# Moving a residual addition from VectorE to GpSimd, with row-tiled mask matmuls and layer-norm statistics taken 16 tiles ahead, in a gated cross-attention kernel

## What was changed

- The residual of tile t-2: VectorE's one operation on PSUM becomes a scaled copy on ScalarE (`attn`) and an addition on GpSimd. On VectorE the second norm's statistics move from behind the first MAX8 round to behind four replacements.
- First norm: statistics of tiles 0 to 15 are taken in the set-up slots (8 to 15 in slot t = -1), of tile t+16 in slot t; the inverse deviations are computed in groups with buffers for all 32 tiles.
- The mask matmuls use 32 rows each, in three row groups, instead of 128 rows; the block-diagonal keys are packed in 10 head columns per batch instead of 16.
- x loads wait only for the fourth load before, and loads 2 to 7 are issued ahead of the FFN weights.
- Order: GpSimd does the new state after the norms' deviations (it was first in the slot), and the old part ahead of the minimum's subtraction; ScalarE does the transposed y ahead of the last gate's evacuation; TensorE's first gate is split in two pieces around two groups of transposes.

```diff
 GpSimd
+            def first_deviations(n, lo, hi):
+                pool.wait_ge(ln1_var, hi)
+                nc.gpsimd.tensor_scalar(ve1[:, lo:hi], mv1[:, lo:hi, 1], EPS, None, ALU.add).then_inc(ln1_eps, 1)
+                pool.wait_ge(ln1_eps, n + 1)
+                nc.gpsimd.tensor_tensor(rs1[:, lo:hi], ve1[:, lo:hi], minus_half[:].broadcast_to([P, hi - lo]),
+                                        ALU.pow).then_inc(rs1_in, 1)
+                pool.wait_ge(rs1_in, n + 1)
+                nc.gpsimd.tensor_tensor(nm1[:, lo:hi], mv1[:, lo:hi, 0], rs1[:, lo:hi], ALU.mult).then_inc(ln1_nm, 1)
+                pool.wait_ge(ln1_nm, n + 1)
+                nc.gpsimd.tensor_scalar(nm1[:, lo:hi], nm1[:, lo:hi], -1.0, None, ALU.mult).then_inc(rstd1, 1)
+
+            def residual(s):
+                at_least(pool, biased, s + 1)
+                at_least(pool, attn_in, s + 1)
+                nc.gpsimd.tensor_tensor(xres[:, s], xres[:, s], attn[:], ALU.add).then_inc(x2_in, 1)
+
             def slot(i, u):
                 t = 2 * i + u
-                k = i - 3
-                if u == 0 and there(k, IT):
-                    new_state(k)
+                if there(t - 2):
+                    residual(t - 2)
                 if u == 0 and there(i - 2, IT):
...
                                             ).then_inc(yTl_in, 1)
-                if there(t + 4):
-                    inverse_deviation(t + 4, mv1, ve1, rs1, nm1, ln1_var, ln1_eps, rs1_in, rstd1, xhat_in)
                 if there(t - 2):
                     inverse_deviation(t - 2, mv2, ve2, rs2, nm2, ln2_var, ln2_eps, rs2_in, rstd2, yhat_in)
+                for n, (lo, hi) in enumerate(LN1_GROUPS):
+                    if t == max(n - 4, lo - AHEAD + 1):
+                        first_deviations(n, lo, hi)
+                if u == 0 and there(i - 3, IT):
+                    new_state(i - 3)
+                if u == 1 and there(i - 2, IT):
+                    old_part_of(i - 2)
                 if there(t + 1):
...
                 if u == 0 and there(i - 1, IT):
                     state_low(i - 1)
-                if u == 1 and there(i - 2, IT):
-                    old_part_of(i - 2)
 VectorE
                     largest(top1, u, range(FIRST_HEADS))
-                if there(t - 2):
-                    s = t - 2
-
-                    at_least(dve, biased, s + 1)
-                    at_least(dve, attn_ps, s + 1)
-                    nc.vector.scalar_tensor_tensor(xres[:, bass.ds(s, 1), :],
-                                                   o_ps[:, D:2 * D].rearrange("p (o d) -> p o d", o=1),
-                                                   tg[:, 0:1], xres[:, bass.ds(s, 1), :], ALU.mult, ALU.add
-                                                   ).then_inc(x2_in, 1)
                 if there(t):
                     largest(top1, u, range(FIRST_HEADS, H)).then_inc(top1_in, 1)
+                if there(t):
+                    hold(dve, held, top1_in, t + 1)
+                    take_out(neg, top1, u, range(BEFORE_STATS))
                 if there(t - 2):
                     s = t - 2
                     hold(dve, held, x2_in, s + 1)
                     hold(dve, held, rstd2, s)
                     nc.vector.bn_stats(st2[:], xres[:, bass.ds(s, 1), :]).then_inc(ln2_stat, 1)
                 if there(t):
-                    hold(dve, held, top1_in, t + 1)
-                    take_out(neg, top1, u, range(H - FIRST_HEADS))
+                    take_out(neg, top1, u, range(BEFORE_STATS, BEFORE_STATS + 3))
                 if there(t - 2):
                     hold(dve, held, ln2_stat, t - 1)
                     nc.vector.bn_aggr(mv2[:], st2[:]).then_inc(ln2_var, 1)
                 if there(t):
-                    take_out(neg, top1, u, range(H - FIRST_HEADS, H)).then_inc(left_in, 1)
+                    take_out(neg, top1, u, range(BEFORE_STATS + 3, H)).then_inc(left_in, 1)
...
-                if u == 1 and slot_is(i, -1):
+                if t == -1:
+                    for s in range(8, 16):
+                        spread(s)
+                        variance(s)
                     set_up_values(range(3, KC))
...
-                if there(t + 5):
-                    s = t + 5
-
-                    hold(dve, held, x_in, 16 * (i + 3 + u))
-                    hold(dve, held, rstd1, s)
-                    nc.vector.bn_stats(st1[:], xres[:, bass.ds(s, 1), :]).then_inc(ln1_stat, 1)
+                if AHEAD <= t + AHEAD < T:
+                    spread(t + AHEAD)
...
-                if there(t + 5):
-                    hold(dve, held, ln1_stat, t + 6)
-                    nc.vector.bn_aggr(mv1[:], st1[:]).then_inc(ln1_var, 1)
+                if AHEAD <= t + AHEAD < T:
+                    variance(t + AHEAD)
+                for s in {-5: (0,), -4: (1,), -3: (2, 3), -2: (4, 5, 6, 7)}.get(t, ()):
+                    spread(s)
+                    variance(s)
 ScalarE
+                if there(t - 2):
+                    s = t - 2
+                    at_least(act, x2_in, s)
+                    at_least(act, attn_ps, s + 1)
+                    nc.scalar.activation(attn[:], o_ps[:, D:2 * D], ACT.Copy, scale=tg[:, 0:1]).then_inc(attn_in, 1)
                 if there(t - 1):
                     s, v = t - 1, 1 - u
 
                     at_least(act, kept_in, s + 1)
                     nc.scalar.activation(kept[:, v], kept[:, v], ACT.Abs).then_inc(mag_in, 1)
 TensorE
-                    mm(s_ps[:, a, 0:n * NK], first_row[:],
-                       mbias[:, bass.ds((i + 1) // IB, 1), :].broadcast_to([P, n, NK]), start=True, stop=True)
+                    r = slice(ROW_TILE * a, ROW_TILE * (a + 1))
+                    mm(s_ps[:, a, 0:n * NK], first_row[r],
+                       mbias[r, bass.ds((i + 1) // IB, 1), :].broadcast_to([ROW_TILE, n, NK]), start=True, stop=True)
```

More of the change, by code:

```diff
@@ L46 @@
 HB = 6
-SCORE_TILES = ((0, P, 1, 2, 4, 2, 0), (0, 64, 0, 0, 4, 0, 0), (64, P, 0, 4, 4, 1, 0), (0, 64, 1, 0, 2, 0, 4), (64, P, 1, 6, 2, 1, 4))
+KW = 10
+KEY_COLS = ((0, 4), (4, KW))
+SCORE_TILES = ((0, P, 1, 6, 4, 2, 0), (0, 64, 0, 0, 4, 0, 0), (64, P, 0, 0, 4, 1, 0), (0, 64, 1, 4, 2, 0, 4), (64, P, 1, 4, 2, 1, 4))
+ROW_TILE = 32
 HEAD_RUNS = ((0, 4, 0), (4, 2, 8), (6, 4, 4), (10, 2, 14), (12, 4, 10))
@@ L101 @@
 FIRST_HEADS = 12
+BEFORE_STATS = 4
 PART = (2, 2, 0, 1)
@@ L111, with ln1_group @@
 FIRST, LAST = -3, IT + 1
+LN1_GROUPS = ((0, 1), (1, 2), (2, 4), (4, 8), (8, 16)) + tuple((s, s + 1) for s in range(16, T))
+AHEAD = 16
+def ln1_group(s):
+    return next(n for n, (lo, hi) in enumerate(LN1_GROUPS) if lo <= s < hi)
 BEGIN, END = IT + 1, IT + 1
@@ L133, in build @@
         state_l = sb("state_l", [P, 3, KD, 2 * P], F32R)
-        kbd = sb("kbd", [P, B, KD, HC, NK])
+        kbd = sb("kbd", [P, B, KW, NK])
         vbd = sb("vbd", [P, B, KC, VW])
@@ L151, in build @@
         minus_half = sb("minus_half", [P, 1])
-        st1, mv1, ve1, rs1 = sb("st1", [P, 6]), sb("mv1", [P, 2]), sb("ve1", [P, 1]), sb("rs1", [P, 1])
-        nm1, nm2 = sb("nm1", [P, 1]), sb("nm2", [P, 1])
+        st1, mv1, ve1, rs1 = sb("st1", [P, 2, 6]), sb("mv1", [P, T, 2]), sb("ve1", [P, T]), sb("rs1", [P, T])
+        nm1, nm2 = sb("nm1", [P, T]), sb("nm2", [P, 1])
         st2, mv2, ve2, rs2 = sb("st2", [P, 6]), sb("mv2", [P, 2]), sb("ve2", [P, 1]), sb("rs2", [P, 1])
         xhat = sb("xhat", [P, 2, D])
+        attn = sb("attn", [P, D])
         xT = sb("xT", [P, KD, 2, P])
@@ L181, in build @@
         o += HC
+        kmask = stage[:, o:o + KW]
+        o += KW
         ctx_in = stage[:, o:o + KD * B * NK].rearrange("p (k n) -> p k n", k=KD)
@@ L203, in build @@
         w_in, ctx_come, wqo_come, ffn_come = sem("w_in"), sem("ctx_come"), sem("wqo_come"), sem("ffn_come")
-        x_in, held = sem("x_in"), sem("held")
+        x_in, held = [sem(f"x_in{n}") for n in range(4)], sem("held")
+        ln1_nm = sem("ln1_nm")
         row_set = sem("row_set")
@@ L221, in build @@
             sem("probT_ps"), sem("probT_in"), sem("ctx_ps"), sem("rden_in"), sem("ctxn_in"))
-        ctxT_ps, ctxT_in, attn_ps, biased, x2_in = (
-            sem("ctxT_ps"), sem("ctxT_in"), sem("attn_ps"), sem("biased"), sem("x2_in"))
+        ctxT_ps, ctxT_in, attn_ps, attn_in, biased, x2_in = (
+            sem("ctxT_ps"), sem("ctxT_in"), sem("attn_ps"), sem("attn_in"), sem("biased"), sem("x2_in"))
         yhat_in, yT_ps, yT_in, yTl_in = sem("yhat_in"), sem("yT_ps"), sem("yT_in"), sem("yTl_in")
@@ L256, in load @@
             def load(i):
-                sp.dma_start(xres[:, bass.ds(2 * i, 2), :],
-                             x_rows[bass.ds(2 * P * i, 2 * P), :].rearrange("(u p) d -> p u d", p=P)
-                             ).then_inc(x_in, 16)
+                at_least(sp, x_in[i % 4], 16 * (i // 4))
+                sp.dma_start(xres[:, 2 * i:2 * i + 2, :],
+                             x_rows[2 * P * i:2 * P * (i + 1), :].rearrange("(u p) d -> p u d", p=P)
```

(79 more changed lines are left out.)

## The computation

```python
# x: 4 x 1024 x 256, ctx: 4 x 77 x 256, all float32
q, k, v = ln(x) @ wq.T + bq, ctx @ wk.T + bk, ctx @ wv.T + bv     # 16 heads of 16
scores = q @ k.T / 4                      # per head, 77 keys
scores = where(mask, scores, -big)
keep the 64 largest of the 77 scores per query, the others -big   # top-k
x = x + tanh(g0) * (softmax(scores) @ v @ wo.T + bo)
y = ln(x)                                 # then a gated recurrence over the 4 batches
for b in range(4):                        # c: 1024 x 256
    f, i = sigmoid(y[b] @ wf.T + c @ uf.T + bf), sigmoid(y[b] @ wi.T + c @ ui.T + bi)
    c = f * c + i * tanh(y[b] @ wc.T + c @ uc.T + bc)
x = x + tanh(g1) * tanh(y @ wo2.T + c_final @ uo.T + bo2)
```

## Baseline

| | |
|---|---|
| time, median of 3 runs | 530.36 us (529.24 to 531.59) |
| profiled execution: its time, its span | 529.28 us, 527.6 us |
| TensorE busy | 450.5 us, 85% |
| VectorE busy | 496.0 us, 94% |
| ScalarE busy | 288.1 us, 55% |
| GpSimd busy | 317.3 us, 60% |
| share of VectorE in the chain of waits that ended last | 83% |

### Its profile

One profiled execution on the slowest core, in us unless ns is written; L12 is line 12 of the kernel. 1 busy time (PEld: TensorE's weight loads), 2 busy tenths in 40 slices (PEclk: granted clock), 3 DMA queues, 4 the chain that ended last, 5 costly groups with the idle time before them and its releaser, 6 DMA issues.

```text
span 527.6 us, 12044 instructions
## 1 busy us (share of the span) xinstructions
PE 450.5 (85%) x3260; PEld 396.8 (75%) x3260; DVE 496.0 (94%) x3429; ACT 288.1 (55%) x575; POOL 317.3 (60%) x411
## 2 busy tenths in 40 slices
PE   5776679998989898989899998989898989789960
PEld 3545457887878797979797887878797979688960
DVE  2699999999999999999999999999999999996777
ACT  2345446565656656465656565656656465536552
POOL 4693954474857566574747474857566564625744
PEclk9985788999999999999999999999999999979995
DMA  8532100000000000000000000000000000000224
GB/s 240 163 95 80 41 1 1 2 2 2 1 1 2 2 1 2 1 2 1 2 2 2 1 2 2 2 2 1 2 2 2 1 2 2 1 2 1 81 80 159
DMA packets 12865, 13.04 MB, mean 25 GB/s; under 512 B 1152, under 2 KB 12672, under 8 KB 12800
## 3 DMA queue, kind: packets, MB, share of 16 engines
q1 hardware_dynamic: 12800, 12.29, 7.5%
HBM read 8.10 MB, written 4.19 MB: 23 GB/s over the span
## 4 chain that ended last, share of the span: by engine, by line
DVE 83%; PE 7%; DMA 3%; issue 3%; SPq 1%; ACT 1%; POOL 0%; DVEq 0%; ACTq 0%
DVE top L487 26%; DVE kept L493 20%; DVE neg L493 20%; DVE negmin L533 8%; DMA xres<-x_dram 3%; PE s_ps L893 2%; PE g_ps L893 2%; DVE xres L509 2%; DVE st L519 2%; DVE xres L601 2%; DVE rden L549 1%; PE c_ps L1009 1%; DVE mv L570 1%; SPq L268 1%; PE pt_ps L862 1%
## 5 line engine op out<-in xcount | busy, mean ns | idle before, releaser
L487 DVE MAX8 top<-neg 128x8 f32<-128x77 f32 x1024 | 151.4, 219 | 0.0
L346 POOL TENSOR_TENSOR neg<-neg,negmin 128x1232 f32<-128x1232 f32 x32 | 72.0, 2251 | 64.4 <-DVE negmin L533 64.4
L493 DVE MATCH_REPLACE8 neg<-top,neg 128x77 f32<-128x77 f32 x512 | 107.1, 219 | 0.0
L493 DVE MATCH_REPLACE8 kept<-top,neg 128x77 f32<-128x77 f32 x512 | 106.7, 219 | 0.0
L1009 PE MATMUL c_ps<-vbd,probT 128*128 128x51 f32 (+2 forms) x640 | 76.4, 277 | 0.1
L1009 PEld LDWEIGHTS c_ps<-vbd,probT 128*128 128x128 f32 (+1 forms) x640 | 76.1, 196 | 0.2 <-ACT probT L648 0.2
L322 POOL TENSOR_SCALAR ve<-mv 128x1 f32<-128x1 f32 x64 | 17.4, 271 | 87.9 <-DVE mv L525 77.2
L648 ACT ACTIVATE probT<-pt_ps,escale 128x512 f32<-128x512 f32 x64 | 44.6, 699 | 42.7 <-PE pt_ps L862 42.7
L862 PE MATMUL pt_ps<-ident,kept 128*128 128x128 f32 x320 | 48.5, 284 | 14.0 <-issue 7.0
L698 ACT ACTIVATE kept<-kept 128x1232 f32<-128x1232 f32 x32 | 39.4, 1230 | 30.6 <-DVE kept L493 30.4
L941 PE MATMUL s_ps<-kbd,qT 64*128 64x154 f32 (+2 forms) x320 | 55.0, 399 | 0.0
(11 more groups left out here) (164 smaller groups left out, 1178.6 us busy)
## 6 DMA issues: line engine op xcount, KB each, us to landing
xres<-x_dram SPq DMA_DIRECT2D x16, 256.0 KB, 2.7
out_dram<-xres SPq DMA_DIRECT2D x16, 256.0 KB, 2.2
hpre<-w_ffn_dram SPq DMA_DIRECT2D x1, 2048.0 KB, 8.8
hpre<-w_attn_dram SPq DMA_DIRECT2D x1, 512.0 KB, 4.2
brow<-brows_dram SPq DMA_DIRECT2D x1, 384.0 KB, 4.2
hpre<-ctxT_dram SPq DMA_DIRECT2D x1, 308.0 KB, 3.1
wa<-w_attn_dram SPq DMA_DIRECT2D x1, 256.0 KB, 3.8
wa<-w_attn_dram SPq DMA_DIRECT2D x8, 32.0 KB, 2.6
```

Source lines behind the costliest of these rows:

```text
L346: nc.gpsimd.tensor_tensor(neg[:, v], neg[:, v], negmin[:, v].rearrange("p (h o) -> p h o", o=1) .broadcast_to([P, H, NK]), ALU.add).then_i ...
L487: done = nc.vector.max(top[:, h], neg[:, u, h])
L493: done = nc.vector.match_replace(dst[:, u, h], top[:, h], neg[:, u, h], -BIG)
```

## On the chip

New time over old: 1.0038, so close to no change.

The changed kernel takes 532.15 us (median of 20 runs, 530.82 to 533.6) against 530.33 us before in the same sessions: ratio 1.0038, 95% interval 1.0028 to 1.0049. It is a little slower. The profiled execution has a span of 529.7 us, against 527.6.

The account below looks back on a forecast made before the run. The prediction took VectorE's throughput to bound the kernel between 100 and 400 us. It summed 530.4 - 9 (residual) - 2.5 (set-up statistics) + 1 (last two tiles) = 520 us, 8 in 10 between 514 and 527.

Parts of the forecast that it names:

- VectorE's queue sets the pace, and its feeders keep up: Between 100 and 400 us: VectorE, busy 299.9 of 300 us, sets the pace; removing its work shortens the span if feeders arrive.
- a tile gains 0.28 us from the residual: Each tile: moving the residual off VectorE frees 0.38 us of queue, about 0.1 us returns as uncovered MAX8 wait.
- The 9 us: All 32 tiles: the net 0.28 us per tile from moving the residual, summed to 9 us, with 12 us as bound.
- moving eleven tiles' statistics into the set-up wins about 2.5 us: Set-up: first-norm statistics of eleven more tiles, some 0.5 us each, fill VectorE's waits for TensorE, winning about 2.5 us.
- the residual's longer route costs 1 us: Last two tiles: VectorE waits for the residual's ScalarE copy and GpSimd addition, some 0.7 us each; about 1 us lost.
- The rival: Even tiles: GpSimd's longer handshakes make VectorE wait; 0.8 us per tile gives 532 us or more; no separate chance stated.

## Review

### Why the prediction was wrong

The main cause: in the traces the change makes VectorE's steady tiles (4 to 30, cut at the start of each tile's first MAX8) faster by 8.9 us in all, as it was meant to, and gives 11.1 us back in three places that come once. The set-up ahead of tile 0 is 4.9 us longer, of which 3.8 us are the statistics of eight tiles that were put on VectorE there; for the other 1.1 us TensorE's first values come later, for a reason that no run isolates. Tiles 0 to 3 take 4.1 us more, since eight weight subtractions stand ahead of the first residual on GpSimd. The tail, from tile 31 to the end, is 2.1 us longer, mainly since four tanh stand ahead of the last residual's copy on ScalarE. With the eight tiles' statistics back in the slots, the subtractions spread over three slots and the copy ahead of the tanh, the kernel took 523.06 us against 529.49 us of the kernel before.

- **That VectorE's queue sets the pace, and its feeders keep up.** Right for the steady tiles, not at the two ends. Tiles 4 to 30 took 380.78 us before and 371.87 after, with VectorE busy for 298.8 of the 300 us from 100 to 400 us.
- **That a tile gains 0.28 us from the residual: 0.38 us of queue less 0.1 us for a wait that the statistics had hidden.** Right in kind and nearly in size. With the residual put back on VectorE and all else as changed, a tile took 0.25 us more. A tile's 32 MAX8, each counted to the start of the next operation, then take 4.51 us, and 4.61 us with the residual gone: that is the 0.1 us of the uncovered wait. The 9 us for it were too much: the last two residuals stand in the tail and not in the queue of a tile, so it is 0.25 us in 30 tiles, 7.5 us.
- **That moving eleven tiles' statistics into the set-up wins about 2.5 us.** Wrong, and this step has the wrong sign. They were credited with filling VectorE's waits there, such as one of 2.53 us for TensorE. The eight that stand in the last slot of the set-up fill none: they are 4.36 us of VectorE in a row, ahead of the first MAX8. What leaves the slots gives only 0.17 us a tile, since there a pair stands between operations that have to wait for one another (a tile with the pair took 14.12 us before, one without 13.95), 1.9 us for the eleven tiles. The set-up grew by 4.9 us, 3.8 of them by this step, so the term is a loss of 1.9 to 3.0 us. With the eight back in the slots the kernel took 528.81 us instead of 532.15.
- **That the residual's longer route costs 1 us, in the last two tiles alone.** Wrong in place and size. The prediction asked when the operations of a steady slot are ready, and not what stands ahead of the residual in GpSimd's and ScalarE's programs in the slots that differ. On GpSimd these were the eight subtractions, 9.87 us, put there when nothing urgent followed: tile 2 took 17.87 instead of 14.11 us. With them spread over three slots it took 13.86 us and the kernel 529.25. On ScalarE they were four tanh, 2.19 us: with the copy ahead of them the tail took 64.4 us instead of 66.3 (64.2 before), and the kernel 530.72 us.
- **The rival: that GpSimd comes too late in every even tile, 532 us or more.** Its number came true, its mechanism did not. Its sum put the end of the minimum's subtraction near 13.1 us after the tile's start, which was nearly right (12.9), but against a VectorE period of 13.3 us that no row shows: even with the gain a tile takes 13.87 us, or 13.70 without first-norm statistics. In the tile that starts at 119.34 us the subtraction ends at 132.19 us, 1.0 us before VectorE's next tile. In the later even tiles GpSimd no longer has the first norm's deviations to do, and 2.35 us are left. GpSimd's subtraction, and the MAX8 that needs it, in the tile that starts at 285.38 us:

```profile
294.48 2.25 POOL L392 TENSOR_TENSOR neg<-neg,negmin 128x1232 f32<-128x1232 f32 x1
...
299.08 2.34 DVE L545 MAX8 top<-neg 128x8 f32<-128x77 f32 x16
```

GpSimd held VectorE up, but in tile 2, by work that comes once.

The two engines did not slow each other where it can be read: the residual's move is worth 0.25 us a tile, the 16 final replacements of a tile with their loads take 3.31 us from start to start before (2.24 + 1.07) and after (2.24 + 1.07), and GpSimd's additions of this size take 734 to 736 ns in both. The Trainium skill, on the page "Perfetto Trace Analysis", section "Optimizing Scalar/DVE Operations", warns that GpSimd and VectorE share an SBUF read port, "so offloading operations between those two might not help". The traces do not bear that out for this kernel. The Trainium skill's page "SBUF — State Buffer", section "Who interferes with whom", confines the conflict to VectorE operations with two SBUF inputs or in a two-port mode, which agrees with that; no run here tries such a pair on purpose.

### What to carry to other kernels

When an operation moves to another engine, read that engine's program in every slot that differs from the steady one (the first tiles, weight preparation, the tail), and ask what stands ahead of it there: here 9.87 us of weight preparation without haste became a 3.9 us stall of VectorE. Work moved out of a loop whose engine is never idle into a set-up is only won where the set-up's critical engine really waits at that very place, and what it gives back in the loop is the difference between tiles with it and without it, not its duration: 0.17 us a tile here, against 0.55 us for the pair in the set-up. When a large gain does not show, cut the span at the same instruction of each tile and subtract: a steady gain and losses that come once separate at once. Tails of the same program differed by up to 1.3 us between executions here, so smaller terms need more than one trace.

### What the runs showed of the hardware

- The listed duration of a VectorE operation is not its cost. The mean MAX8 is listed at 219 ns before, 224 after, and 231 with the residual put back, while a tile with the same operations takes 14.12 us both before and with the residual put back. The pace is in the starts.
- What an operation of VectorE costs depends on what stands around it. First-norm statistics and their aggregation take 0.55 us where such pairs follow one another, and lengthen a tile by 0.16 to 0.17 us where they stand between operations that have to wait for one another.
